# Four edits to a four-block vision kernel on one core: where bias products stand in the scan, how a double norm is scaled, two orders of work

## The diff under test

- The bias products are done in eight groups of two blocks, in pairs 23, 24, 25, 28, 29, 30, 31 and 31 by the list `BIAS_AT`, of which the loop does group n in pair `BIAS_AT[n]`. In an odd pair of that list the three products of zeros are left out.
- The double norm is one power: 1 / sqrt(var (1 + eps) + eps^2). The second value and `unscale`, its square root, are computed after the normed rows; GpSimd takes the root in an instruction of its own (`unscaled`), ahead of the norm of image 1 and of the memsets. The first logits product on VectorE waits for it.
- In the first expert stage the first four hidden products stand ahead of the logits.
- In the last stage VectorE's queue has one gate product of image 1 between each two other items, the first ahead of `fours_added(0)`; the five products of zeros are gone.

```diff
+BIAS_AT = [23, 24, 25, 28, 29, 30, 31, 31]
...
             def norm_scale(n, im):
                 tt = slice(TPI * im, TPI * im + TPI)
-                rows_ = 2 if n == 1 else 1
                 pool.wait_ge(var_ready, norm_no(n, im) + 1)
-                pool.tensor_tensor(rstd[:, 0:rows_, tt], ve[:, 0:rows_, tt], mhalf[:, 0:rows_, tt], ALU.pow)\
-                    .then_inc(rstd_ready, 1)
-
-            pool.memset(mhalf[:], -0.5).then_inc(pool_step, 1)
+                pool.tensor_tensor(rstd[:, 0, tt], ve[:, 0, tt], mhalf[:, 0, tt], ALU.pow).then_inc(rstd_ready, 1)
+
+            def unscaled(im):
+                tt = slice(TPI * im, TPI * im + TPI)
+                pool.wait_ge(spread_var, im + 1)
+                pool.tensor_tensor(unscale[:, tt], ve[:, 1, tt], mhalf[:, 1, tt], ALU.pow).then_inc(unscale_ready, 1)
+
+            pool.memset(mhalf[:, 0], -0.5).then_inc(pool_step, 1)
...
             pool.memset(xp, 0.0).then_inc(zeroed, 1)
+            pool.memset(mhalf[:, 1], 0.5).then_inc(half_ready, 1)
...
             norm_scale(1, 0)
+            pool.wait_ge(half_ready, 1)
+            unscaled(0)
             norm_scale(1, 1)
+            unscaled(1)
             pool.wait_ge(sum_done, PAIRS // 2)
...
-                half = n // 2
-                if n == 2:
+                half = n // 4
+                if n == 4:
                     pe.wait_ge(bias_half, 1)
-                for q in range(4):
-                    p = 2 * (n % 2) + q // 2
-                    blk = 4 * p + 2 * half + q % 2
+                for q in range(2):
+                    p = n % 4
+                    blk = 4 * p + 2 * half + q
...
-                if n == 1:
+                if n == 3:
                     last.then_inc(bias_half, 1)
-                if n == 3:
+                if n == 7:
                     last.then_inc(bias_seen, 1)
...
-                else:
+                elif i not in BIAS_AT or i % 2 == 0:
                     add_zeros()
...
-                if 23 <= i < 27:
-                    bias_blocks(i - 23)
+                for n, pair_no in enumerate(BIAS_AT):
+                    if pair_no == i:
+                        bias_blocks(n)
...
                 if stage == 0:
-                    logits_of(0, 0)
                     pe.wait_ge(w1_scaled, 1)
                 if im == 0:
                     hidden(f, 0, 0)
+                if stage == 0:
+                    logits_of(0, 0)
...
                 four_turned(im, 3)
-                if im == 0:
-                    keep_warm(5, 5)
...
                 if n == 1:
-                    link(dve.tensor_scalar(ve[:, 0, tt], mv[:, tt, 1], EPS[n], None, ALU.add))
-                    link(dve.reciprocal(sq[:, tt], ve[:, 0, tt]))
-                    link(dve.tensor_tensor(sq[:, tt], sq[:, tt], mv[:, tt, 1], ALU.mult))
-                    dve.tensor_scalar(ve[:, 1, tt], sq[:, tt], EPS[1], None, ALU.add).then_inc(var_ready, 1)
+                    dve.tensor_scalar(ve[:, 0, tt], mv[:, tt, 1], 1.0 + EPS[1], EPS[1] * EPS[1], ALU.mult, ALU.add).then_inc(var_ready, 1)
...
-                if n == 1:
-                    link(dve.tensor_tensor(rstd[:, 0, tt], rstd[:, 0, tt], rstd[:, 1, tt], ALU.mult))
                 for t in of_image(im):
...
                 if n == 1:
-                    link(dve.tensor_tensor(unscale[:, tt], ve[:, 1, tt], rstd[:, 1, tt], ALU.mult))
+                    link(dve.tensor_scalar(ve[:, 1, tt], mv[:, tt, 1], EPS[1], None, ALU.add))
+                    link(dve.reciprocal(sq[:, tt], ve[:, 1, tt]))
+                    link(dve.tensor_tensor(sq[:, tt], sq[:, tt], mv[:, tt, 1], ALU.mult))
+                    dve.tensor_scalar(ve[:, 1, tt], sq[:, tt], EPS[1], None, ALU.add).then_inc(spread_var, 1)
...
                 if f == 0:
+                    dve.wait_ge(unscale_ready, im + 1)
                     dve.tensor_tensor(tiles(lg[:, ee], TPI), tiles(from_pe, TPI), spread_last(unscale[:, tt], e_n), ALU.mult)\
...
             router_top(3, 1)
+            gate_mul(1, 0)
             fours_added(0)
+            gate_mul(1, 1)
             combine_four(0, 2, False)
-            gate_mul(1, 0)
+            gate_mul(1, 2)
             combine_four(0, 3, False)
-            gate_mul(1, 1)
+            gate_mul(1, 3)
             router_second(3, 1)
-            gate_mul(1, 2)
+            gate_mul(1, 4)
             router_weights(3, 1)
-            for j in range(3, 6):
-                gate_mul(1, j)
+            gate_mul(1, 5)
             weighted_four(1, 0)
```

More of the change, by code:

```diff
@@ L264, in build @@
         dve_step, pool_step = sem("dve_step"), sem("pool_step")
+        spread_var, unscale_ready, half_ready = sem("spread_var"), sem("unscale_ready"), sem("half_ready")
         var_ready, rstd_ready, ln_ready = sem("var_ready"), sem("rstd_ready"), sem("ln_ready")
```

## The program it belongs to

```python
x = x + L0_conv(ln_c(x), ...)       # selective scan in four directions
t = t + L0_ffn(ln_t(t), ...)        # 8 experts, top 2, GELU, a norm of its own inside
x = x + L1_conv(ln_c(x), ...)       # neighbourhood attention 7x7
t = t + L1_ffn(ln_t(t), ...)        # 8 experts, top 2, GELU
x = x + L2_conv(ln_c(x), ...)       # involution 3x3
t = t + L2_ffn(ln_t(t), ...)        # 8 experts, top 1 with capacity, ReLU
x = x + L3_conv(ln_c(x), ...)       # 1x1
t = t + L3_ffn(ln_t(t), ...)        # 16 experts, top 2, silu(x w1) * (x w2)
```

```python
logits = xt @ Wr + br
xn = (xt - mu) * rsqrt(var + 1e-5)
xe = xn * ln_g + ln_b
h  = gelu(xe @ W1 + b1); y = h @ W2 + b2
```

## Baseline

| | |
|---|---|
| times of three runs, us | 303.6, 306.68, 306.26 (median 306.26) |
| profiled execution, us | 304.53 |
| its span in the trace, us | 302.7 |
| busy share of PE, DVE, ACT, POOL | 90%, 75%, 51%, 40% |
| chain that ended last | PE 53%, DVE 30%, issue 9%, ACT 4%, POOL 3% |
| mean granted clock of TensorE | 0.992 of full speed |

### Profiler output for the unedited kernel

How to read it: one execution, slowest core, us unless ns; L and a number is a source line. 1 busy time by engine, 2 the same in 40 slices (tenths; PEclk the granted TensorE clock), 3 DMA queues, 4 the chain that set the end, 5 groups by cost and what they waited for, 6 DMA issues and landing times.

```text
span 302.7 us, 4945 instructions
## 1 busy us (share of the span) xinstructions
PE 273.8 (90%) x1746; PEld 136.3 (45%) x1746; DVE 227.1 (75%) x624; ACT 154.3 (51%) x337; POOL 121.6 (40%) x79
## 2 busy tenths in 40 slices
PE   6999999999999997889996899999989979799792
PEld 2433222222222442245563678655556544466461
DVE  3328999999999999775849666557675474886955
ACT  2166664556456443727662777667514664234250
POOL 4002999999999977442000535100010000002002
PEclk9999999999999999999999999999999999989999
DMA  5993000000000000050000000000000000000000
GB/s 154 313 369 155 0 0 1 2 1 0 2 1 0 2 0 2 6 202 1 2 0 2 2 0 2 2 0 3 0 0 2 1 3 0 0 2 0 10 2 9
DMA packets 5290, 9.50 MB, mean 31 GB/s; under 512 B 2721, under 2 KB 3425, under 8 KB 5010
## 3 DMA queue, kind: packets, MB, share of 16 engines
q1 hardware_dynamic: 5266, 9.19, 9.2%
HBM read 9.06 MB, written 0.13 MB: 30 GB/s over the span
## 4 chain that ended last, share of the span: by engine, by line
PE 53%; DVE 30%; issue 9%; ACT 4%; POOL 3%; DMA 1%; DVEq 0%; POOLq 0%
DVE arena L1355 12%; PE ps L912 6%; PE ps L897 6%; PE ps L1162 4%; DVE arena L1342 4%; DVE x L1470 3%; PE ps L786 3%; PE ps L712 3%; PE ps L828 2%; PE ps L1065 2%; PE ps L834 2%; PE ps L675 2%; PE ps L927 2%; PE ps L1052 2%; PE ps L669 2%
## 5 line engine op out<-in xcount | busy, mean ns | idle before, releaser
L430 POOL TENSOR_TENSOR arena<-arena 128x1024 f32<-128x1024 f32 x31 | 72.5, 2357 | 13.2 <-DVE arena L1355 13.1
L1355 DVE TENSOR_TENSOR_SCAN arena<-ps,arena 128x1024 f32<-128x1024 f32 x32 | 72.5, 2281 | 0.4 <-ACT ps L518 0.4
L518 ACT ACTIVATE ps<-ps,aneg 128x510 f32<-128x510 f32 x64 | 39.5, 656 | 28.6 <-PE ps L786 28.5
L396 POOL TENSOR_TENSOR rstd<-ve,mhalf 128x2 f32<-128x2 f32 (+1 forms) x14 | 10.6, 756 | 105.0 <-DVE ve L1265 97.2
L786 PE MATMUL ps<-arena 32*128 32x510 f32 x128 | 36.5, 635 | 3.5 <-DVE arena L1342 2.8
L544 ACT ACTIVATE arena<-ps,cols 128x256 f32<-128x256 f32 x64 | 25.5, 473 | 14.4 <-PE ps L899 13.7
L1342 DVE TENSOR_TENSOR arena<-ps,arena 128x1024 f32<-128x1024 f32 x26 | 31.2, 1202 | 0.7 <-PE ps L792 0.7
L792 PE MATMUL ps<-arena 32*128 32x512 f32 x104 | 29.1, 634 | 0.0
L834 PE MATMUL ps<-idle 128*128 128x512 bf16 x93 | 25.3, 382 | 0.0
L1470 DVE SCALAR_TENSOR_TENSOR x<-ps,ww,x 128x64 f32<-128x64 f32 x86 | 17.9, 277 | 9.0 <-PE ps L927 8.9
L1162 PE MATMUL ps<-xt,arena 64*128 64x256 f32 x64 | 18.0, 416 | 3.8 <-DVE arena L1676 3.8
(11 more groups left out here) (198 smaller groups left out, 532.2 us busy)
## 6 DMA issues: line engine op xcount, KB each, us to landing
arena<-in_w SPq DMA_DIRECT2D x5, 512.0 KB, 5.6
bias<-in_rpb SPq DMA_DIRECT2D x1, 1408.0 KB, 9.8
w<-in_w SPq DMA_DIRECT2D x2, 512.0 KB, 7.1
arena<-in_w SPq DMA_DIRECT2D x1, 1024.0 KB, 11.3
arena<-in_w_conv SPq DMA_DIRECT2D x1, 576.0 KB, 3.9
w_bc<-in_w_bc SPq DMA_DIRECT2D x1, 512.0 KB, 6.3
c<-in_c SPq DMA_DIRECT2D x1, 336.0 KB, 5.5
arena<-in_spread SPq DMA_DIRECT2D x1, 256.0 KB, 6.5
```

Source lines behind the costliest of these rows:

```text
L430: pool.tensor_tensor(hc[:, i % HC_SLOTS], states[i % STATE_SLOTS], c_all, ALU.mult).then_inc(hc_done, 1)
L518: act.activation(a, a, ACT.Exp, scale=aneg[:, q:q + 1]).then_inc(exp_done, 1)
L1355: dve.tensor_tensor_scan(h, decay_banks(i).rearrange("p s l -> p (s l)"), h, 0.0, ALU.mult, ALU.add).then_inc(scan_done, 1)
```

## Expected

The scan was taken as a chain over TensorE, then VectorE, with another limit in each other edited stage. Terms 0.61 + 0.45 + 1.83 = 2.9 us, from a start of 305.4, gave 302.5, range 299.8 to 306.0.

## On the chip

Change in run time: -1.2%.

The changed kernel takes 302.29 us (median of 20 runs, 299.95 to 304.6), the kernel before 306.28 us (20 runs beside it, 303.31 to 308.0): ratio 0.9878, 95% interval 0.9852 to 0.9903. That is 1.2% faster; the forecast was 302.5. The profiled execution took 301.54 us with a span of 299.7, against 304.53 and 302.7.

The account below looks back on a forecast made before the run.

Parts of the forecast that it names:

- The scan: Scan stage, pairs 26 to 28: both VectorE waits for TensorE go, gain 0.61 us.
- the bound that was given: Scan stage: gain between 0 and 0.61 us, as VectorE is busy for the rest.
- the two idle times in brackets: VectorE's waits in the scan: 0.35 us before the scan of pair 26, 0.26 before the product of pair 28.
- The norm: First expert norm: normed rows 1.1 us earlier, but gain 0, because TensorE's 17 idle products (the cover) hold the turn.
- The logits order: First expert stage: GELUs start 0.55 us earlier, gain 0.45 us, bounds 0 and 0.55.
- rival 3: First expert stage: GpSimd's power and memsets hold VectorE past its cover, losing up to 1.2 us net, 303.6; chance 0.12.
- the 0.2 us of cover: First expert stage: weighted sums end near 142.85, TensorE wants them at about 143.05, so holding VectorE 1.2 us costs 0.
- The gate order: Last stage, image 1: gate pair 5 at 286.65 instead of 288.48, gain 1.83 us, bounds 1.0 and 2.1.
- Rivals 4 and 5: Last stage doesn't pay, 304.3, chance 0.08; clock falls at 285.5 and stays down to the end, 310.5, chance 0.05.
- The clock: TensorE: half speed at 264 to 267; one more such stretch makes the sum 1.4 instead of 2.9 us.
- rival 1: One more half-speed stretch of TensorE on the path loses 1.5 us, 304.0; chance 0.15.
- the start: Time of the kernel before that the gain is taken from: 305.4 us, the middle of 306.26 and 304.53.

Follow-up runs that it names:

- Experiment 5: Kernel before with only the zero products of pairs 23 and 25 dropped, bias products left in four groups: 304.16 us against 306.14.
- experiment 6: Changed kernel with 11 instead of 17 idle products ahead of the first expert norm's turn: 300.76 us against 306.14 for the kernel before.
- Experiment 8: Changed kernel with the last stage's five idle products put back: 302.74 us against 306.14 for the kernel before.
- Experiments 11 and 12: 11: changed kernel, 11 idle products at first norm, memsets before second power, zeros in three waits, 298.55 us; 12: kernel before plus those zeros, 303.69.
- experiment 9: Changed kernel with 11 instead of 17 idle products at the first norm and memsets ahead of image 1's second power: 300.56 us against 306.28.
- experiment 10: Changed kernel with 11 idle products at first norm, memsets before second power, seven zero products behind the last stage's first logits: 300.54 us against 306.28.
- experiments 1 to 4: Kernel before with one edit each: scan 304.22 us, double norm 305.25, logits order 305.37, gate order 304.15, against 306.13.

## Review

### Why the prediction was right, and where it only came out right

**The scan.** Mechanism right, term too small: 0.95 us for the 0.61 forecast, past the bound that was given. The prediction took the two idle times in brackets for all that could go. But neighbours on VectorE overlap: two scans in a row take 4.46 us together, where one takes 2.28 to 2.29, so the second starts some 0.1 us before the first ends. From scan 25 to the product the kernel before took 109.18 - 104.00 = 5.18 us, the one after 108.35 - 103.97 = 4.38: 0.80 for brackets of 0.61. Ahead of the next scan another 0.12 went (1.24 to 1.12 from the product's start). Here an idle time in a bracket is less than what goes when the wait goes. Experiment 5 shows that the two sets of zeros were enough, the larger share of the saving in the prediction's sum (0.75 of 1.24 us in each of pairs 23 and 25).

**The norm.** Right at its place: 1.1 us earlier rows, nothing at the turn, and experiment 6 shows the cover. The 0.37 us in the third expert layer were not foreseen, and could not be read from the rows: they are time in which VectorE issued nothing, for a reason that the trace doesn't show. The edit changes how many instructions stand ahead of that place in VectorE's program (622 instead of 624 that the page counts, and other waits); that a hole in issuing the program moved is a guess, and no run tests it.

**The logits order.** 0.41 alone, for 0.45. In the whole change 0.17, because rival 3 came true, though far below its price: GpSimd's memsets held VectorE past the 0.2 us of cover and took 0.24. The prediction had put 0.7 us on the power and 0.7 on one memset, 1.4 as the bound, and the weighted sums just under the cover; measured, the power costs nothing and two memsets together 1.6 (1.77 for 0.16). Rival 3's time has a slip: 1.8 less 0.2 of cover, counted from the forecast, gives 304.1 and not 303.6, since the forecast already holds the 0.45. The Trainium skill (SBUF — State Buffer, Who interferes with whom) says that a VectorE instruction in a form that uses the pair of ports shared with GpSimd is blocked for the whole of a GpSimd instruction that has the pair. The trace agrees up to the end of the first memset, 1.17 of the 1.77 us (138.63 to 139.80); beyond it the step was held on through the next, and in experiment 6 through the next two. The same section of the Trainium skill says that VectorE instructions with two SBUF inputs contend with a GpSimd instruction that reads SBUF. Beside the 0.70 us power no such wait shows: the second router step took 0.19. Beside GpSimd's sum of four it does: the subtraction of the last router takes 0.64 us before and after.

**The gate order.** 1.95 for 1.83, within its bounds, with TensorE idle for 0.99 us ahead of gate pair 5, where 1.15 was laid out. Gate pair 5 moved 2.07 us for the forecast 1.83. Experiment 8 adds what the prediction didn't divide: 1.35 are the order, 0.60 the dropped products. Rivals 4 and 5 fall: no other wait took the place, and the clock in that stage is 1.00 in the profile.

**The clock.** The prediction held that the stretch at 264 might or might not come and that one more might. Both happened in the profile: none at 264 after, one at 224 instead, as the windows of the changed kernel show.

```profile
222.00:225.00 3.00, 1.94 (x8) 1.02 (x8) 2.06 (x10) 0.89 (x2) 0.79 (x1) 0.82 0.00 0
225.00:228.00 3.00, 3.00 (x9) 1.97 (x8) 1.75 (x5) 0.00 (x0) 0.00 (x0) 0.61 0.00 0
...
264.00:267.00 3.00, 2.63 (x20) 1.32 (x18) 2.76 (x12) 1.29 (x3) 0.00 (x0) 1.00 0.00 0
```

No edit lies near either. The involution's products in the changed kernel, and in experiment 8's profile:

```profile
224.17 4.11 PE L1134 MATMUL ps<-arena,w_i 128*128 128x256 f32 x10 [0.56 <-ACT arena L638]
```

```profile
224.16 2.57 PE L1134 MATMUL ps<-arena,w_i 128*128 128x256 f32 x10 [0.56 <-ACT arena L638]
```

The products stand at the same time within 0.01 us, behind the same idle times of 0.51 and 0.56 us, and take 4.11 us in one and 2.57 in the other: with the same timing the clock falls in one execution and not in another. The 1.54 us between them bear out the 1.5 that rival 1 put on one such stretch. One profile could not say what the clock does to the median. Experiments 11 and 12 show the size: with the waits filled, the spread is 1.2 to 1.3 us instead of 4.5 to 4.7, and the medians move down by 2.4 (before) and, beside the 1.54 of experiment 9, by 2.2 (after). Which of the three waits counts is open: the last stage's alone did nothing to the median (experiment 10), the involution's alone were not run, nor were the same products at other places.

**The time.** 302.5 for 302.29 is closer than the working was. The sum was 2.9 for 3.44, and the start was 305.4 where the median turned out 306.28; on the right start the right sum gives 302.84. The 0.55 left lies in the spread: the median stands 2.97 us above the fastest run before and 2.34 above it after. That fewer of the changed kernel's executions have falls, or shorter ones, fits the clocks of its runs (10 of 20 at 0.99 or more, 12 of the 31 of the kernel before beside experiments 1 to 4); why is open. So the forecast is so near by luck: a start 0.88 us too low offset a sum 0.55 too small and a clock that fell less.

### What to carry to other kernels

A product of zeros that keeps an engine busy is worth its place only in a wait: the same kernel gained by dropping zeros where VectorE waited behind them (0.95 and 0.60 us) and by adding them where TensorE waited (2.2 us of the median). Read a step's gain start to start and not from the idle bracket, and when a GpSimd instruction moves, list every VectorE step that it and its neighbours in the queue will now stand beside. When the runs of one kernel come in steps, look at the granted clock of each before explaining a median by an edit.

### What the runs showed of the hardware that was not expected

- Three GpSimd memsets in a row (1.80, 0.6 and 0.5 us) held a VectorE step on 128x2 numbers past the end of the first: for 1.77 us to the end of the second, and in experiment 6 for 2.24 us to the end of the third (0.16 without them). A GpSimd power of 128x2 that reads SBUF held none of the router's steps (0.17 to 0.19 us with and without it).
- TensorE fell to half speed at waits of only 0.51 and 0.56 us around two narrow products (128x16 weights), in some executions and not in others of the same timing. Four 512-column products of zeros in these waits and seven in a wait of 1.91 us brought the mean clock of the best version to 0.999 in its profile.
- VectorE stood 0.37 us longer between two instructions, with nothing in the trace to wait for, in six profiles of six without the norm edit and in none of eight with it.
